# A two-layer graph network on one core: hardware loops against written-out programs of the five engines

## The chip, the cores and the metric

The kernel runs on one core of a Trainium2 chip. The metric is the device time of one execution in microseconds (us), as the median of the runs.

## What is computed

50,000 nodes of 128 features and 12,500 edges, in float32, pass two layers. Cut to what matters, the reference is:

```python
h = jnp.maximum(_layernorm(x, axis=-1), 0.0)
u = segment_sum(h[src], dst, N) + segment_sum(edge_attr, dst, N)
out = relu(u @ W1 + b1) @ W2 + b2 + h
x = x + layernorm(out) * gamma + beta
h = jnp.maximum(_layernorm(x, axis=-1), 0.0)
messages = silu(concat([h[src], edge_attr]) @ mw1 + mb1)
aggregated = segment_sum(messages, dst, N)
x = x + h + silu(concat([h, aggregated]) @ uw1 + ub1) @ uw2 + ub2
```

The edges come sorted by `dst`. Only nodes that are a `dst` need the aggregates; all other nodes are plain rows.

## The kernel before

**Tiles.** A group is 7 tiles of 128 rows (896 rows, `G = 7`). There are 14 groups of source nodes (gathered by `src`), 14 of destination nodes (gathered by `dst`) and 56 dense groups (all nodes in order). `plan` puts them into a line of 84 groups: 14 pairs of source and dense, 4 dense, 14 pairs of destination and dense, 24 dense.

**Ticks.** Each engine runs its own program, a function `step` that is called for one tick `s` after the other, from -3 up to 104. In tick `s` an engine works on several groups at once at different stages: DVE takes the statistics of group `s` (L1231), of the first layer's sum of group `s - 2` (L1259) and of the result of group `s - 4` (L1278), and between them the small steps of a chain that makes the reciprocal deviations (L1195 to L1217, 21 elements a partition). Its large additions are `V` (L1242, source groups only), the constant row (L1247), gamma (L1252), `Z` (L1274) and `Y` (L1297). ACT normalizes (L932, L959, L1011). PE transposes and multiplies, in a fixed order within a tick, with the window sums (L392, L394) and the aggregates (L1061) of destination groups ahead of the product for `Y` (L1086, L1090). POOL adds beta to the loaded rows (L832, once a tick, its first step), multiplies by gamma (L835), and issues 7 indirect DMAs for a source or destination group: gathers of rows (L846), slot writes (L869), slot reads (L885), and later the replacing of messages' rows (L904). SP issues all plain loads and stores.

**Stages.** Ticks 0 to 27 are the source stage, 32 to 59 the destination stage, 60 to 83 dense groups with the messages of the second layer from tick 64 on, and 87 to 104 the update of the destination nodes, which POOL scatters to the output (L545, L550).

**Order.** Nothing schedules at run time. Engines wait on semaphores for counts that follow from `s`. Where `s` is a number, the count is a constant. Where the tick is inside a hardware loop, `Tick.at` makes the count an expression of the loop's register, and the engine's sequencer computes it ahead of the wait. `plan` also returns the loops: ticks 12 to 23, 40 to 55, 68 to 75 and 93 to 100. `run` (L152 on) writes out the ticks ahead of each loop and makes one body of `BODY = 4` ticks for the loop itself, which then runs 3, 4, 2 and 2 times:

```python
with eng.Fori(0, (hi - lo) // BODY) as body:
    for u in range(BODY):
        step(Tick(lo + u, body, (hi - lo) // BODY))
```

The functions that `run` calls outside the ticks (`leaders_*`, `sums_*`) hold loops of their own inside an `If` that is not entered with these inputs.

Of the kernel before, what the change touches and what calls it, by code (L numbers as in the profile page):

```python
# [39 lines left out]
BODY = 4  # L40
# [8 lines left out]
def plan(n_edge_groups, n_dense_groups):  # L49

    first = [SRC, DENSE] * n_edge_groups
    gap = [DENSE] * 4
    second = [DST, DENSE] * n_edge_groups
    rest = [DENSE] * (n_dense_groups - 2 * n_edge_groups - 4)
    kinds = first + gap + second + rest
    lag, ahead = 8, 3
    loops = []
    start = 0
    for part in (first, gap, second, rest):
        lo, hi = start + lag + (BODY if start == 0 else 0), start + len(part) - ahead  # L60
        if part is rest:
            lo, hi = max(lo, start + 4 + 4), min(hi, start + 4 + n_edge_groups)
        if hi - lo >= 2 * BODY:
            lo += (start - lo) % BODY
            loops.append((lo, lo + (hi - lo) // BODY * BODY))
        start += len(part)
    upd = len(kinds) + 3
    lo = upd + 6
    loops.append((lo, lo + (upd + n_edge_groups - lo) // BODY * BODY))
    return kinds, loops, len(first), len(first + gap + second) + 4, upd  # L70


class Tick:
# [15 lines left out]
def gnn_program(nc, x, e, src_t, dst_t, prev_t, keys, after, ident, edge_no, edge_row, w1, b1, w2, b2, gamma, beta,  # L89
# [8 lines left out]
    assert D == P and NT % G == 0 and NG % 2 == 0  # L98

    kinds, loops, src_span, MSG0, UPD0 = plan(NG, ND)  # L100
    NQ = len(kinds)
    MEET = src_span + 1
# [1252 lines left out]
```

How the kernel before makes its waits and increments, by code:

```python
    def wait_x(eng, t, x_loaded, x_gathered, back=0):  # L128
        q = t.s - back
        if kinds[q] == DENSE:
            eng.wait_ge(x_loaded[q % 4], t.at(x_loads, back))
        else:
            eng.wait_ge(x_gathered[(count(q, SRC, DST) - 1) % 2], t.at(x_gathers, back))
# [282 lines left out]
        def update_sync(sp, t):  # L417
            i, n, there = update(t)
            if not there:
                return
            if n == 0:
                sp.wait_ge(mt_done, NG)
                sp.wait_ge(mm_done, NG)
                sp.wait_ge(eq_done, NG)
                sp.wait_ge(h_done, NQ)
                sp.wait_ge(x_beta, NQ)
                for k in range(2):
                    sp.wait_ge(msg_stored[k], 16 * (NG // 2))
            if n >= 2:
                sp.wait_ge(us_done, i - 1)
            window(sp, VG[n % 2], m_d, i * GR, up_in[n % 2])
            sp.dma_start(KR[n % 2][:], keys[bass.ds(i * GR, GR)].partition_broadcast(P)).then_inc(up_in[n % 2], 16)
            if n >= 4:
                sp.wait_ge(ut2_done, i - 3)
            sp.dma_start(UH[n % 4][:], group_rows(hd_d, i * GR)).then_inc(uh_in[n % 4], 16)
            if n >= 4:
                sp.wait_ge(uy_done, i - 3)
            sp.dma_start(MQ[n % 4][:], group_rows(zd_d, i * GR)).then_inc(uz_in[n % 4], 16)
# [5 lines left out]
        def update_vector(dve, t):  # L444
            i, n, there = update(t, 2)
            if there:
                dve.wait_ge(ut2_done, i + 1)
                if n == 0:
                    dve.wait_ge(qe_stored[0], 16 * (NG // 2))
```

## Time and profile before

| what | value |
|---|---|
| median of 3 runs | 1373.66 us (1369.39 to 1375.84) |
| span of the profiled execution | 1380.1 us, 19385 instructions |
| mean granted clock of TensorE | 0.831 |
| busy: DVE, POOL, PE, ACT | 84%, 71%, 68%, 64% |
| moved by DMA | 171.58 MB, mean 124 GB/s |

The profiled execution is a run of its own; its time is told by its span, which is 6.4 us above the median of the others. Shares of busy time are means over stages with different limits, so stretches are read apart. On DVE and POOL an instruction that waits for the port that the two share shows as a long instruction, not as idle time: DVE's small steps take 0.16 us, and up to 2.9 us where POOL is in the way.

### The profile page before, as it was taken

What the parts mean: (1) busy time and instruction counts of PE and PEld (TensorE: products, weight loads), DVE (VectorE), ACT (ScalarE), POOL (GpSimd) and SP (SyncE); (2) the same over time, 40 slices, a digit from 0 to 9 for tenths busy, and PEclk for the clock granted to TensorE, in tenths of its full rate; (3) what the DMA queues carried; (4) which work ended last, traced back from release to release, by engine and by line L of the source; (5) the groups of instructions that cost most, each with busy time, mean ns of one, the idle gap of its engine ahead of it and who ended that gap; (6) DMA issues with size and microseconds to landing.
All of it is one profiled execution on the core that took longest, in us unless ns stands there. A gap on an engine that the chain in (4) does not pass through costs nothing. (4 is left out here: it accounts for less than half of the span.)

```text
span 1380.1 us, 19385 instructions
## 1 busy us (share of the span) xinstructions
PE 941.0 (68%) x4673; PEld 640.6 (46%) x4673; DVE 1165.7 (84%) x3820; ACT 878.5 (64%) x1976; POOL 973.0 (71%) x928
## 2 busy tenths in 40 slices
PE   1235345544538888888788883558887876899990
PEld 1223233323326665565555652335564543477770
DVE  5868897898899979999999989999999999644540
ACT  1576677676676767786777866777877777422110
POOL 7888888888855876888878855468888722007775
PEclk9557766767679999999999996567999987899996
DMA  4533433433362223334223332244555420456740
GB/s 128 83 89 111 147 98 103 150 117 101 113 199 97 74 74 107 114 120 146 95 97 103 125 94 80 98 148 154 182 182 166 153 94 28 163 175 216 260 157 33
DMA packets 72496, 171.58 MB, mean 124 GB/s; under 512 B 19635, under 2 KB 26315, under 8 KB 72418
## 3 DMA queue, kind: packets, MB, share of 16 engines
q1 hardware_dynamic: 53602, 151.21, 33.8%
q0 software_dynamic: 18816, 19.51, 5.5%
q14 instruction: 51, 0.42, 0.1%
q8 instruction: 27, 0.44, 0.1%
HBM read 105.95 MB, written 71.03 MB: 128 GB/s over the span
## 5 line engine op out<-in xcount | busy, mean ns | idle before, releaser
L932 ACT ACTIVATE work<-x_in,minus_mean_rstd,rstd 128x128 f32<-128x128 f32 x588 | 235.1, 481 | 218.6 <-DVE minus_mean_rstd L1217 218.5
L846 POOL DMA_INDIRECT x_in<-in_x,gather_index x196 | 217.4, 1109 | 63.9 <-issue 63.6
L1131 PE MATMUL ps<-h1T,UW 128*128 128x512 f32 x224 | 146.3, 794 | 131.9 <-DVE h1T L1304 131.9
L1011 ACT ACTIVATE h<-x,minus_mean_rstd,rstd 128x128 f32<-128x128 f32 x588 | 234.6, 483 | 0.0
L959 ACT ACTIVATE work<-work,minus_mean_rstd,rstd 128x128 f32<-128x128 f32 x588 | 234.3, 481 | 0.0
L1231 DVE BATCH_NORM_STATS2 stats<-x_in 128x6 f32<-128x128 f32 x588 | 164.4, 282 | 54.5 <-DMA x_in<-in_x,gather_index 54.5
L832 POOL TENSOR_TENSOR x_beta<-x_in,beta_row 128x896 f32<-128x896 f32 x84 | 175.3, 2089 | 3.3 <-DVE x L1274 2.2
L1099 PE MATMUL ps<-ident,h 128*128 128x128 f32 x392 | 64.7, 315 | 149.3 <-ACT h L1011 149.0
L1259 DVE BATCH_NORM_STATS2 stats<-work 128x6 f32<-128x128 f32 x588 | 158.3, 282 | 0.0
L869 POOL DMA_INDIRECT slot_of_node_scratch<-map_value,map_index x98 | 128.6, 1312 | 27.8 <-issue 27.8
L835 POOL TENSOR_TENSOR work<-work,gamma_row 128x896 f32<-128x896 f32 x35 | 73.7, 2106 | 104.0 <-ACT work L959 104.0
L1131 PEld LDWEIGHTS ps<-h1T,UW 128*128 128x128 f32 x224 | 55.0, 265 | 194.8 <-DVE h1T L1304 144.8
L1048 PE MATMUL ps<-uT,W 128*128 128x512 f32 x224 | 106.2, 599 | 53.5 <-ACT hidden L945 27.4
L885 POOL DMA_INDIRECT map_value<-slot_of_node_scratch,map_index x98 | 104.3, 1064 | 29.0 <-issue 29.0
L1099 PEld LDWEIGHTS ps<-ident,h 128*128 128x128 f32 x392 | 52.8, 163 | 153.4 <-ACT h L1011 123.4
L1278 DVE BATCH_NORM_STATS2 stats<-x 128x6 f32<-128x128 f32 x588 | 120.4, 274 | 0.1
L385 DVE TENSOR_SCALAR equal<-key_row,key_col_group 128x128 f32<-128x128 int32 (+1 forms) x224 | 116.8, 598 | 2.1
L1086 PE MATMUL ps<-h,ident 128*128 128x512 f32 x224 | 116.6, 650 | 0.0
L550 POOL DMA_INDIRECT out<-msg_h,gather_index x98 | 96.0, 979 | 28.1 <-issue 27.2
L1090 PEld LDWEIGHTS ps<-UW,silu 128*128 128x128 f32 x784 | 106.0, 208 | 18.6 <-issue 6.7
L994 ACT ACTIVATE silu<-ps,UB 128x896 f32<-128x896 f32 x56 | 56.3, 1005 | 88.4 <-PE ps L1131 74.1
L1090 PE MATMUL ps<-UW,silu 128*128 128x128 f32 x784 | 104.6, 289 | 0.0
(115 smaller groups left out, 2148.3 us busy)
## 6 DMA issues: line engine op xcount, KB each, us to landing
x_in<-in_x SPq DMA_DIRECT2D x56, 448.0 KB, 3.9
out<-y SPq DMA_DIRECT2D x56, 448.0 KB, 4.4
key_row<-in_keys SPq DMA_DIRECT2D x28, 448.0 KB, 5.9
e_in<-in_e SPq DMA_DIRECT2D x14, 448.0 KB, 5.3
v_scratch<-v SPq DMA_DIRECT2D x14, 448.0 KB, 6.2
edge_part_scratch<-hidden SPq DMA_DIRECT2D x14, 448.0 KB, 6.2
h_src_scratch<-h SPq DMA_DIRECT2D x14, 448.0 KB, 7.0
v_window<-v_scratch SPq DMA_DIRECT2D x14, 448.0 KB, 4.9
```

The lines of the kernel that those rows point to most:

```text
L832: pool.tensor_tensor(XB[(s - 1) % 4][:], X[(s - 1) % 4][:], each(BT), ALU.add).then_inc(x_beta, 1)
L846: pool.indirect_dma_start(out=X[(s + 3) % 4][:, u, :], out_offset=None, in_=x, in_offset=bass.IndirectOffsetOnAxis(ap=IX[n % 2][:, u:u + 1 ...
L869: pool.indirect_dma_start(out=slot_d, out_offset=bass.IndirectOffsetOnAxis(ap=MX[n % 2][:, u:u + 1], axis=0), in_=MV[n % 2][:, u:u + 1], i ...
L932: ins = act.activation(W[s % 4][:, u, :], X[s % 4][:, u, :], ACT.Relu, bias=nb[:, 0, u:u + 1], scale=rs[:, 0, u:u + 1])
L959: ins = act.activation(W[(s - 2) % 4][:, u, :], W[(s - 2) % 4][:, u, :], ACT.Identity, bias=nb[:, 1, u:u + 1], scale=rs[:, 1, u:u + 1])
L1011: ins = act.activation(H1[q % 2][:, u, :], Z[q % 4][:, u, :], ACT.Relu, bias=nb[:, 2, u:u + 1], scale=rs[:, 2, u:u + 1])
L1090: ins = pe.matmul(PS[2][:, u * P:(u + 1) * P], S1[n % 2][:, u, :], U2[:], start=False, stop=True, skip_group_check=True)
L1099: ins = pe.transpose(PS[0][:, u * P:(u + 1) * P], H1[(s - 5) % 2][:, u, :], ID[:])
L1131: ins = pe.matmul(PS[0][:, lo:hi], UW[:, 0, :], flat(HT[number(s - 5) % 2])[:, lo:hi], start=True, stop=True)
L1231: stats = dve.bn_stats(ST[s % 2][:, 0, u, :], X[s % 4][:, u, :])
L1259: stats = dve.bn_stats(ST[s % 2][:, 1, u, :], W[(s - 2) % 4][:, u, :])
L1278: stats = dve.bn_stats(ST[s % 2][:, 2, u, :], Z[s % 4][:, u, :])
```

## The change

`plan` returns an empty list of loops, so `run` writes out all ticks for every engine. Nothing else changes: the instructions that compute, their order on each engine and what they wait for stay the same. Register arithmetic, loop counters and branches of the tick loops go. Lines after `plan` move up by 12.

```diff
     lag, ahead = 8, 3
-    loops = []
-    start = 0
-    for part in (first, gap, second, rest):
-        lo, hi = start + lag + (BODY if start == 0 else 0), start + len(part) - ahead
-        if part is rest:
-            lo, hi = max(lo, start + 4 + 4), min(hi, start + 4 + n_edge_groups)
-        if hi - lo >= 2 * BODY:
-            lo += (start - lo) % BODY
-            loops.append((lo, lo + (hi - lo) // BODY * BODY))
-        start += len(part)
     upd = len(kinds) + 3
-    lo = upd + 6
-    loops.append((lo, lo + (upd + n_edge_groups - lo) // BODY * BODY))
-    return kinds, loops, len(first), len(first + gap + second) + 4, upd
+    return kinds, [], len(first), len(first + gap + second) + 4, upd
```

DVE's program before, in the first tick of the first loop's body (ticks 12, 16 and 20, source groups), around the addition that makes `V`; REGISTER_ALU and ISA are the sequencer's instructions on registers:

```order
L1231 BN_STATS stats<-x_in 128x6
L1186 REGISTER_ALU
L1210 TENSOR_TENSOR chain<-chain 128x21 [waits chain_done]
L1236 REGISTER_ALU
L1239 ISA [waits h_done]
L1241 REGISTER_ALU [waits e_loaded_1]
L1242 TENSOR_TENSOR v<-work,e_in 128x896 [waits v_stored_1]
L1247 TENSOR_TENSOR work<-work,c_row 128x896
L1186 REGISTER_ALU
L1212 SCALAR_TENSOR_TENSOR chain<-chain 128x21 [waits chain_done]
L1251 REGISTER_ALU
L1252 TENSOR_TENSOR work<-work,gamma_row 128x896 [waits n_done]
```

The same place of DVE's program after the change, in tick 12 (and so in every source tick):

```order
L1219 BN_STATS stats<-x_in 128x6
L1198 TENSOR_TENSOR chain<-chain 128x21 [waits chain_done]
L1230 TENSOR_TENSOR v<-work,e_in 128x896 [waits v_stored_1,e_loaded_1,h_done]
L1235 TENSOR_TENSOR work<-work,c_row 128x896
L1200 SCALAR_TENSOR_TENSOR chain<-chain 128x21 [waits chain_done]
L1240 TENSOR_TENSOR work<-work,gamma_row 128x896 [waits n_done]
```

The register instructions are gone, three of them right ahead of the addition for `V`; the computing instructions and their waits are as they were.

POOL's program before, at the end of the first loop's body (its tick 15, 19 or 23) and the first tick after the loop:

```order
L839 COPY gather_index<-src_index 128x7
L841 REGISTER_ALU
L843 REGISTER_ALU [waits x_beta_done,h_done]
L406 TENSOR_TENSOR sink<-ones 1x1 [waits index_done]
L846 DMA x_in<-in_x,gather_index 128x128 x7
L164 REGISTER_ALU
L164 COMPARE_AND_BRANCH
L832 TENSOR_TENSOR x_beta<-x_in,beta_row 128x896 [waits z_done,x_loaded_3]
```

And after the change, where a gather tick meets the next tick:

```order
L827 COPY gather_index<-src_index 128x7
L394 TENSOR_TENSOR sink<-ones 1x1 [waits index_done,x_beta_done,h_done]
L834 DMA x_in<-in_x,gather_index 128x128 x7
L820 TENSOR_TENSOR x_beta<-x_in,beta_row 128x896 [waits z_done,x_loaded_3]
```

The counter and the branch are gone, and the seven gathers are followed by the next tick's addition.

## Rows read from the trace of the kernel before

**Rows 1.** Table of windows: stretch, then busy us of each engine (instructions).

```profile
core 0: us, PE busy (x) PEld busy (x) DVE busy (x) ACT busy (x) POOL busy (x), PEclk, DMA share, GB/s
209.30:262.90 53.60, 27.67 (x108) 17.45 (x108) 45.63 (x168) 37.91 (x92) 44.47 (x43) 0.66 0.40 120
...
423.80:544.00 120.20, 107.30 (x595) 75.52 (x595) 108.29 (x364) 89.16 (x195) 91.09 (x88) 0.97 0.31 99
544.00:659.70 115.70, 97.91 (x533) 67.78 (x533) 115.42 (x361) 86.96 (x193) 95.37 (x94) 0.94 0.34 114
659.70:775.80 116.10, 98.13 (x533) 67.81 (x534) 115.82 (x361) 87.02 (x193) 95.45 (x93) 0.94 0.34 113
775.80:831.50 55.70, 45.80 (x238) 30.64 (x238) 51.55 (x173) 43.55 (x98) 37.60 (x35) 0.94 0.26 83
931.00:1039.50 108.50, 89.77 (x430) 60.03 (x430) 106.67 (x333) 85.38 (x192) 90.22 (x84) 0.88 0.54 173
1039.50:1093.90 54.40, 43.81 (x224) 29.99 (x224) 54.33 (x167) 43.09 (x97) 46.08 (x42) 0.94 0.51 160
```

**Rows 2.** Timeline of POOL, one body of the first loop: start, duration, engine, line.

```profile
212.70 2.08 POOL L832 TENSOR_TENSOR x_beta<-x_in,beta_row 128x896 f32<-128x896 f32 x1
...
216.80 1.73 POOL L869 DMA_INDIRECT slot_of_node_scratch<-map_value,map_index  x1 [0.30 <-issue]
...
225.75 2.10 POOL L832 TENSOR_TENSOR x_beta<-x_in,beta_row 128x896 f32<-128x896 f32 x1
...
238.92 2.08 POOL L832 TENSOR_TENSOR x_beta<-x_in,beta_row 128x896 f32<-128x896 f32 x1
...
266.29 2.09 POOL L832 TENSOR_TENSOR x_beta<-x_in,beta_row 128x896 f32<-128x896 f32 x1
```

**Rows 3.** Timeline of POOL, update stage: first looped tick, first straight one, last.

```profile
1257.42 0.22 POOL L545 COPY gather_index<-leader_index 128x7 int32 x1
...
1332.10 0.20 POOL L545 COPY gather_index<-leader_index 128x7 int32<-128x7 int32 x1
...
1359.92 0.23 POOL L545 COPY gather_index<-leader_index 128x7 int32<-128x7 int32 x1
```

**Rows 4.** DMA queues with packets from 220 to 330 us, all of them.

```profile
q1 hardware_dynamic: 3799, 12.12, 33.8%
q0 software_dynamic: 1805, 1.85, 6.9%
```

**Rows 5.** Page, part 3, the queues that carry instructions: packets, MB, share.

```profile
q14 instruction: 51, 0.42, 0.1%
q8 instruction: 27, 0.44, 0.1%
```

**Rows 6.** Timeline of DVE around the addition for V, looped (216 us), straight (323 us).

```profile
216.56 1.09 DVE L1242 TENSOR_TENSOR v<-work,e_in 128x896 f32<-128x896 f32 x1
...
218.57 0.17 DVE L1212 SCALAR_TENSOR_TENSOR chain<-chain 128x21 f32<-128x21 f32 x1
...
323.60 1.08 DVE L1242 TENSOR_TENSOR v<-work,e_in 128x896 f32<-128x896 f32 x1
...
325.61 0.19 DVE L1212 SCALAR_TENSOR_TENSOR chain<-chain 128x21 f32<-128x21 f32 x1
```

**Rows 7.** Timeline of POOL in straight source ticks, one before and two behind the loop.

```profile
145.77 2.10 POOL L832 TENSOR_TENSOR x_beta<-x_in,beta_row 128x896 f32<-128x896 f32 x1
159.09 2.10 POOL L832 TENSOR_TENSOR x_beta<-x_in,beta_row 128x896 f32<-128x896 f32 x1
...
319.86 2.08 POOL L832 TENSOR_TENSOR x_beta<-x_in,beta_row 128x896 f32<-128x896 f32 x1
...
323.96 2.63 POOL L869 DMA_INDIRECT slot_of_node_scratch<-map_value,map_index  x1 [0.30 <-issue]
...
333.93 2.10 POOL L832 TENSOR_TENSOR x_beta<-x_in,beta_row 128x896 f32<-128x896 f32 x1
...
347.55 2.10 POOL L832 TENSOR_TENSOR x_beta<-x_in,beta_row 128x896 f32<-128x896 f32 x1
```

**Rows 8.** Timeline of DVE in straight destination ticks, an addition for Y.

```profile
516.39 1.09 DVE L1297 TENSOR_TENSOR y<-ps,x 128x896 f32<-128x896 f32 x1 [9.25 <-PE ps L1090]
```

## The prediction

> **What bounds the kernel now.** I read the page first, then stretches of the run laid against each other (tables of windows), then the timelines of POOL and DVE inside them, and last the queues that bring code. The trace has a control built in: 44 of the ticks run inside hardware loops (12 to 23, 40 to 55, 68 to 75, 93 to 100), the others are already written out. So each stage can be read in both forms.
>
> In the source stage (ticks 12 to 23) one loop body of 4 ticks takes 53.6 us, and DVE is busy for only 45.63 of them, ACT 37.91, PE 27.67 [rows 1]. POOL is the bound: its busy time is 44.47, and nearly all of the rest is the 0.30 us that stand before each of its 28 indirect DMAs as issue [rows 1, 2]. In the destination stage (ticks 40 to 55) DVE is busy for 115.42 of 115.7 us [rows 1]: DVE bounds, with its waits for the port that it shares with POOL counted as busy. The dense stage with the messages (68 to 75) is bound by DVE as well (106.67 of 108.5). The last stage is a row of scatters on POOL, about 9.3 us a tick [rows 3].
>
> **What the change removes.** On DVE the register additions ahead of the waits, on all engines the loop's counter, compare and branch. They are sequencer work. In the destination stage two bodies, with the entry and back edge in between, leave DVE idle for 115.7 - 115.42 = 0.28 us [rows 1]. That is 0.14 us a body, and no more can come back there. I take 0; the bounds are 0 and -11 bodies x 0.14 = -1.5 us.
>
> A back edge could also cost a fetch of code. From 220 to 330 us, some two bodies of the first loop with back edges of every engine, the queues q8 and q14 that carry instructions have no packet at all [rows 4]. The body stays where it was loaded, so a taken branch fetches nothing and its removal returns nothing. The Trainium skill (Runtime: NRT & Kernel Launch, Instruction fetch mechanics) says that a taken branch to a target outside the two resident pages forces a fetch before execution goes on, and names this as a reason to unroll; by that rule the sum would be lower, by the rows it is not. The time of it stands below as a rival.
>
> **What it adds: code to fetch.** Before, the program text holds 77 ticks' worth (105 - 44 + 16 in the four bodies), and 51 + 27 = 78 instruction packets bring it [rows 5]. Written out it is 105 ticks, so about 78 x 105/77 = 106 packets, 28 more. q8 and q14 took 0.1% each of 16 engines' span, 2 x 22.1 us, or 0.57 us a packet. The cost if each new packet stalled the bounding engine for all of that is 28 x 0.57 = 16 us. The near row is straight code with fetches in it: 1039.5 to 1093.9 takes 54.4 us for 4 ticks, the loop just before 108.5 for 8, or 54.25 for 4 [rows 1]. So I take 0, and keep 16 as the bound. The cover is that each engine works from code loaded ahead; if it went, the stall would show on DVE or POOL with no releaser.
>
> **What it moves: DVE's phase against POOL.** Here straight and looped code differ in the trace. In the first source tick of each body DVE has three sequencer instructions right ahead of its `V` addition (L1236, L1239, L1241), which the change removes. There the addition starts at 216.56, and POOL's second slot write at 216.80, 0.24 us after it. That write takes 1.73 us and is over at 218.53, at the boundary between DVE's L1247 and L1252, where the small L1212 stands (218.57) [rows 2, 6]. In straight code the addition starts at 323.60, the write at 323.96, 0.36 after it: the write misses the boundary at 325.61 and takes 2.63 us, behind the next 1.08 us addition too [rows 6, 7]. The gap of 0.1 us in DVE's issue decides over 0.9 us of POOL. POOL's tick, from one x_beta addition to the next, is 225.75 - 212.70 = 13.05 us in the first place of the body and 333.93 - 319.86 = 14.07 us straight [rows 2, 7]. POOL bounds this stage, so that is time of the kernel.
>
> Per body POOL needs 266.29 - 212.70 = 53.59 us [rows 2], 26.80 for a pair of ticks. A straight pair is 14.07 + 13.62 = 27.69 (319.86 to 347.55); another straight gather tick took 159.09 - 145.77 = 13.32 [rows 7], so I take the gather tick at 13.5 and the pair at 27.57. Six pairs: 6 x (27.57 - 26.80) = +4.6 us. The bounds are 0 (the new code falls into the short phase by itself) and 6 x (27.69 - 26.80) = +5.3.
>
> Destination stage, 8 pairs in loops: (115.7 + 116.1)/8 = 28.98 us. Straight code gives two values: 120.2/4 = 30.05 for ticks 32 to 39, and 55.7/2 = 27.85 for ticks 56 to 59 [rows 1]. They lie on both sides, the first with a stall in it, the second with POOL's gathers already ending. I take 0, with bounds 8 x 1.07 = +8.6 and 8 x -1.13 = -9.0.
>
> Dense stage, 4 pairs in a loop: 27.13 against 27.2 straight [rows 1], +0.3 us. Scatters: eight looped ones take (1332.10 - 1257.42)/8 = 9.34 us, straight ones (1359.92 - 1332.10)/3 = 9.27 [rows 3]: 0, bounds -0.5 and 0. SP, ACT and PE lose register work too; none of them bounds a stage, and where DVE bounds it, its 0.28 us of idle time leave no room for a load that came late.
>
> **Sum.** 4.6 + 0.3 = +4.9 us. The profiled execution spans 1380.1 us, 6.4 above the median of 1373.66 that is shown, and the three runs lie 6.5 us apart. So its span would become 1385.0, and the median 1378.6. A measurement of this kernel can tell about 0.5%, 6.9 us, from no change: faster means under 1366.8, slower over 1380.5.
>
> **Rivals.**
> - *The destination stage goes at the pace of its straight ticks (slower).* At 516.39 DVE had stood idle 9.25 us for PE's y product [rows 8], while the looped ticks show 0.28 us idle in 8. PE works off a fixed order, with the window's sums and the aggregates ahead of that product. One such stall in each 8 ticks gives the 30.05 us pace; it decides once PE falls behind DVE's `Y` addition. For it: it happened in straight code only. Against: it came in the run-up of the stage. Time: 1378.6 + 8.6 = 1387.2.
> - *Fetches stall the engines (slower).* 1378.6 + 16 = 1394.6. Against it is the straight dense stage with its unchanged pace.
> - *The stage settles the other way (faster).* The shifted start avoids the 9.25 us, and pairs go at 27.85: 1378.6 - 9.25 - 9.0 = 1360.4. For it: two straight pairs ran so. Against: gathers were missing from the second of them.
> - *The branches do cost.* Seven back edges are taken on each engine (2, 3, 1, 1). If each waited for one packet of code, the change would save 7 x 0.57 = 4.0 us, and without the phase effect the time would be 1369.7. The Trainium skill's rule on taken branches (the page above) would make it so. With that rule the trace does not agree: no packet in 110 us of looping [rows 4].
>
> **How the numbers follow.** Forecast 0.45 (1378.6, own range 1372 to 1385: 0.30 same, 0.15 slower), slow destination stage 0.22 (0.20 slower), fetches 0.08 (slower), settling the other way 0.15 (0.13 faster, 0.02 same), branches 0.10 (0.08 same, 0.02 faster). Together faster 0.15, same 0.42, slower 0.43. The range leaves out the fetch case and most of the fast one: 1366 to 1391; it takes in the bounds of the destination stage on the slow side.
>
> **What would show it.** Right: POOL's slot ticks in the source stage all at 14.05 us, second slot writes at 2.62 us throughout, body times of 4 source ticks at 55.1 instead of 53.6; DVE idle unchanged in the destination stage; some 106 instruction packets. Wrong: slot ticks that still alternate with 13.05 (the loops did not cause them), waits of DVE on PE of 5 us or more between 544 and 780 us (first rival), idle time of DVE or POOL without a releaser (fetches), or pairs of the destination stage under 28.5 us (faster case).

## The result and the profile after

| | kernel before | changed kernel |
|---|---|---|
| median of 10 runs | 1375.46 us (1369.39 to 1378.54) | 1380.95 us (1377.40 to 1385.88) |
| profiled execution, its span | 1380.1 us | 1379.2 us (its time: 1381.01 us) |

The ratio is 1.0042, with a 95% interval from 1.0024 to 1.0059: slower, by 5.5 us, and inside the 0.5% that count as no change here. The profiled execution of before lies above all ten timed runs of that kernel, so the two spans side by side hide the loss. Stages have to be compared one by one. Some of them differ between executions as well: behind the first chain step of tick 88, DVE's last one of that line, the profile of before still runs for 189.4 us and that of after for 184.9, where the ten experiments read 184.1 to 188.2. First the page of after, its span and the queues that bring code:

```profile
span 1379.2 us, 17691 instructions
...
q8 instruction: 39, 0.64, 0.2%
q14 instruction: 65, 0.53, 0.2%
```

1694 instructions are gone from the trace, and 104 packets bring the code instead of 78 [rows 5]. Next, windows of after, at the same ticks as [rows 1] in its order, and at the end the whole source stage and the whole destination stage (stretch, busy us of PE, PEld, DVE, ACT, POOL, TensorE's clock, DMA share, GB/s):

```profile
209.50:263.30 53.80, 24.90 (x108) 16.56 (x108) 45.83 (x168) 37.96 (x91) 44.58 (x43) 0.72 0.39 120
425.80:542.80 117.00, 104.10 (x595) 73.05 (x596) 108.29 (x364) 89.17 (x195) 92.03 (x88) 1.00 0.31 102
542.80:659.70 116.90, 95.13 (x533) 66.72 (x534) 116.22 (x361) 86.87 (x193) 95.82 (x92) 0.97 0.34 113
659.70:778.90 119.20, 99.48 (x533) 68.69 (x534) 116.73 (x361) 87.26 (x193) 99.73 (x94) 0.93 0.33 111
778.90:834.10 55.20, 45.55 (x238) 30.59 (x238) 52.13 (x172) 43.47 (x98) 39.53 (x36) 0.94 0.26 84
933.60:1042.50 108.90, 86.84 (x430) 58.91 (x430) 108.76 (x334) 85.49 (x192) 92.16 (x84) 0.91 0.54 172
...
154.45:318.40 163.95, 77.54 (x324) 50.29 (x324) 137.59 (x500) 113.74 (x271) 136.29 (x127) 0.72 0.39 118
...
542.80:778.90 236.10, 194.62 (x1065) 135.40 (x1066) 232.95 (x721) 174.13 (x385) 195.55 (x185) 0.95 0.34 112
```

The same two stages of the kernel before:

```profile
155.70:316.40 160.70, 82.91 (x324) 53.19 (x324) 136.89 (x499) 113.67 (x271) 133.30 (x127) 0.68 0.40 121
...
544.00:775.80 231.80, 196.04 (x1065) 135.60 (x1065) 231.24 (x721) 173.98 (x385) 190.82 (x186) 0.94 0.34 114
```

The source stage (ticks 12 to 23) went from 160.7 to 164.0 us, the destination stage (40 to 55) from 231.8 to 236.1, and the ticks between them that lead up to the latter (32 to 39) from 120.2 to 117.0. In both stages POOL's busy time grew by about as much as the stage: 3.0 of 3.3 us, and 4.7 of 4.3.

**Source stage.** POOL in after, a tick with slot writes from one x_beta addition to the next, then a tick with gathers:

```profile
239.36 2.09 POOL L820 TENSOR_TENSOR x_beta<-x_in,beta_row 128x896 f32<-128x896 f32 x1
...
243.47 2.62 POOL L857 DMA_INDIRECT slot_of_node_scratch<-map_value,map_index  x1 [0.30 <-issue]
...
253.41 2.10 POOL L820 TENSOR_TENSOR x_beta<-x_in,beta_row 128x896 f32<-128x896 f32 x1
...
266.73 2.09 POOL L820 TENSOR_TENSOR x_beta<-x_in,beta_row 128x896 f32<-128x896 f32 x1
```

And DVE beside it, with the addition for `V` and the small step that follows the next addition:

```profile
243.12 1.08 DVE L1230 TENSOR_TENSOR v<-work,e_in 128x896 f32<-128x896 f32 x1
...
245.12 0.18 DVE L1200 SCALAR_TENSOR_TENSOR chain<-chain 128x21 f32<-128x21 f32 x1
```

The slot tick takes 253.41 - 239.36 = 14.05 us, the gather tick 13.32. The second write comes 0.35 us after the `V` addition, misses the boundary between DVE's additions at 245.12 and takes 2.62 us: the picture of the straight ticks [rows 6, 7] now stands inside the former loop. Of the six slot ticks of the stage five take 14.03 to 14.07 us and one 13.23; in before three of the six take 13.03 to 13.05.

**The run-up.** At the place of [rows 8] DVE's wait is shorter in after:

```profile
515.25 1.09 DVE L1285 TENSOR_TENSOR y<-ps,x 128x896 f32<-128x896 f32 x1 [6.04 <-PE ps L1078]
```

PE was late there because of its clock. The aggregates in both kernels, first a window and a timeline row of before, then of after:

```profile
500.40:507.80 7.40, 7.40 (x33) 5.84 (x32) 6.71 (x32) 6.46 (x15) 5.94 (x5) 0.54 0.39 145
...
502.08 7.40 PE L1061 MATMUL ps<-W,hidden 128*128 128x128 f32 x42
```

```profile
503.30:508.40 5.10, 5.10 (x45) 5.01 (x45) 5.07 (x23) 5.10 (x12) 4.11 (x4) 1.00 0.44 167
...
503.39 4.96 PE L1049 MATMUL ps<-W,hidden 128*128 128x128 f32 x42
```

The granted clock was 0.54 in the one stretch (near the level of 1.2 GHz) and 1.00 in the other (2.4 GHz). Ahead of both it was 1.00, with PE busy for 4.70 of the last 7.40 us in before and for 7.61 of the last 10.30 in after. The same 42 products took 7.40 us at the one clock and 4.96 at the other; these 2.4 us lie within the wait that is shorter by 3.2, and that wait is the 3.2 us by which this stretch shrank. Whether the change causes that is asked below.

**Destination stage.** POOL's groups in before, in the 16 ticks (count, busy us, mean ns of one, idle us before them and what ended it):

```profile
L885 POOL DMA_INDIRECT map_value<-slot_of_node_scratch,map_index x58 | 60.0, 1035 | 16.5 <-issue 16.5
L846 POOL DMA_INDIRECT x_in<-in_x,gather_index x56 | 59.4, 1060 | 18.6 <-issue 18.6
...
L835 POOL TENSOR_TENSOR work<-work,gamma_row 128x896 f32<-128x896 f32 x8 | 16.7, 2086 | 4.4 <-ACT work L959 4.4
```

And in after:

```profile
L873 POOL DMA_INDIRECT map_value<-slot_of_node_scratch,map_index x57 | 62.9, 1103 | 20.1 <-issue 20.1
L834 POOL DMA_INDIRECT x_in<-in_x,gather_index x56 | 59.3, 1058 | 17.8 <-issue 17.2 <-DVE x L1262 0.6
...
L823 POOL TENSOR_TENSOR work<-work,gamma_row 128x896 f32<-128x896 f32 x8 | 16.6, 2077 | 0.0
```

In before POOL has 4.4 us of slack in the stage, a wait for ACT. In after that slack is gone: the slot reads cost 3.6 us more of issue time and 2.9 us more of busy time, and of waits for another engine POOL's rows keep the 0.6 us on DVE. POOL bounds the stage now. The 3.6 us are two things. The first of the seven reads stood 0.15 us behind the step before it, and stands 0.47 behind it now, in each of the 8 rows of reads. And once, in tick 47, POOL pauses for 1.79 us between two reads where 0.30 is the rule:

```profile
652.09 1.07 POOL L873 DMA_INDIRECT map_value<-slot_of_node_scratch,map_index  x1 [0.47 <-issue]
654.95 1.00 POOL L873 DMA_INDIRECT map_value<-slot_of_node_scratch,map_index  x1 [1.79 <-issue]
```

The same pause stands at the same read in all seven kernels of this case in which POOL's destination ticks are written out, and in none of the five in which they are looped. No instruction packet moves during it, so it isn't shown to be a fetch, and its cause is open. DVE shows nearly the same busy share in both, because its locks for the shared port count as busy; only their places moved. DVE's groups in before:

```profile
L385 DVE TENSOR_SCALAR equal<-key_row,key_col_group 128x256 f32<-128x256 int32 (+1 forms) x64 | 56.2, 963 | 0.3
...
L1195 DVE TENSOR_TENSOR chain<-stats 128x21 f32<-128x21 f32 x16 | 19.6, 1223 | 0.0
...
L1212 DVE SCALAR_TENSOR_TENSOR chain<-chain 128x21 f32<-128x21 f32 x48 | 10.4, 217 | 0.0
```

and in after:

```profile
L1200 DVE SCALAR_TENSOR_TENSOR chain<-chain 128x21 f32<-128x21 f32 x48 | 40.4, 842 | 0.0
L1183 DVE TENSOR_TENSOR chain<-stats 128x21 f32<-128x21 f32 x16 | 32.3, 2017 | 0.0
...
L373 DVE TENSOR_SCALAR equal<-key_row,key_col_group 128x256 f32<-128x256 int32 (+1 forms) x64 | 17.6, 356 | 1.1
```

A step on 21 elements with a mean of 842 ns is a step that stands in front of the port (a single one of L1195 took 6.20 us in before, at 558.47, so 2.9 us is not the most that such a step can take). The equality tiles fell from 963 to 356 ns and the chain took over their waiting. The Trainium skill (SBUF — State Buffer, SBUF: two separate sides) describes the pair of ports that DVE and GpSimd share as an exclusive lock, held for a whole instruction, with the other engine blocked; the 2.62 us write and these moved waits agree with it.

### The profile page after: what moved, and what is told of

It reads as the page before. It is cut to its first block and busy times, and to the rows that moved or that the text cites. A ratio compares the mean times of both kernels' runs of the same rounds, so it can differ in the third digit from the quotient of the medians.

```text
span 1379.2 us, 17691 instructions
## 1 busy us (share of the span) xinstructions
PE 924.1 (67%) x4673; PEld 632.1 (46%) x4673; DVE 1171.1 (85%) x3820; ACT 878.6 (64%) x1976; POOL 984.9 (71%) x928
## 5 line engine op out<-in xcount | busy, mean ns | idle before, releaser
L1119 PEld LDWEIGHTS ps<-h1T,UW 128*128 128x128 f32 x224 | 54.6, 263 | 200.8 <-DVE h1T L1292 151.5
L873 POOL DMA_INDIRECT map_value<-slot_of_node_scratch,map_index x98 | 109.1, 1114 | 33.0 <-issue 33.0
L1074 PE MATMUL ps<-h,ident 128*128 128x512 f32 x224 | 111.8, 627 | 0.0
L1078 PEld LDWEIGHTS ps<-UW,silu 128*128 128x128 f32 x784 | 102.5, 202 | 17.6 <-issue 4.8
L1200 DVE SCALAR_TENSOR_TENSOR chain<-chain 128x21 f32<-128x21 f32 x264 | 109.4, 414 | 0.4
L1078 PE MATMUL ps<-UW,silu 128*128 128x128 f32 x784 | 101.6, 284 | 0.0
```

Source lines behind the costliest of these rows:

```text
L1078: ins = pe.matmul(PS[2][:, u * P:(u + 1) * P], S1[n % 2][:, u, :], U2[:], start=False, stop=True, skip_group_check=True)
L1119: ins = pe.matmul(PS[0][:, lo:hi], UW[:, 0, :], flat(HT[number(s - 5) % 2])[:, lo:hi], start=True, stop=True)
```

## The experiments

Times are medians beside the kernel before on the same chip, as a ratio with its 95% interval. The stage columns are us of one profiled execution of each kernel, from DVE's first chain step (L1195, L1183 after) of one tick to that of another.

| kernel | ratio | start to 12 | 12 to 23 | 32 to 39 | 40 to 55 |
|---|---|---|---|---|---|
| before | | 155.7 | 160.8 | 120.2 | 231.9 |
| after | 1.0042 [1.0024, 1.0059] | 154.4 | 164.0 | 117.0 | 236.1 |
| e1, DVE alone keeps its loops | 1.0024 [1.0002, 1.0047] | 153.5 | 161.1 | 120.2 | 232.5 |
| e2, DVE alone written out | 1.0017 [0.9999, 1.0036] | 151.5 | 163.9 | 116.7 | 231.9 |
| e3, only the source loop | 1.0019 [0.9998, 1.0041] | 153.4 | 160.7 | 120.2 | 232.2 |
| e4, only the destination loop | 1.0010 [0.9993, 1.0028] | 153.0 | 164.0 | 117.4 | 231.7 |
| e5, after + waits in 3 ticks | 1.0027 [1.0008, 1.0046] | 153.1 | 160.9 | 117.0 | 236.3 |
| e6, after + waits in all source ticks | 0.9937 [0.9915, 0.9958] | 150.6 | 157.4 | 117.0 | 236.0 |
| e7, after again | 1.0035 [1.0012, 1.0059] | 153.8 | 164.3 | 117.0 | 235.5 |
| e8, after + instructions on ACT | 1.0077 [1.0048, 1.0107] | 152.6 | 163.9 | 117.3 | 235.8 |
| e9, POOL alone, destination loop | 0.9995 [0.9979, 1.0012] | 153.2 | 164.3 | 120.5 | 232.2 |
| e10, waits + destination loop | 0.9909 [0.9885, 0.9933] | 149.9 | 157.6 | 117.0 | 231.8 |

**e1 and e2: whose loops matter.** From the kernel before. In e1 SP, POOL, ACT and PE are written out and DVE keeps its loops; in e2 it is the other way round.

```diff
-            run(pool, step, -3, TICKS, loops)
+            run(pool, step, -3, TICKS, [])
```

> Hardware loops on DVE alone, the four other engines written out. Phase theory (DVE's register instructions ahead of its V addition shift it by 0.1 us against POOL): the source stage is as before the change, POOL's slot ticks alternate 13.05 and 14.05 us, 12 source ticks take about 160.7 us and not 164; the time is about that of the kernel before (ratio 0.998 to 1.002). Fetch theory (the cost is the code that PE, ACT, SP and POOL now fetch): most of the change's +0.4% stays, as about 24 of the 26 new instruction packets are other engines' or stay half; ratio 1.003 or more. Destination stage: if DVE's loop sets its pace too, 16 ticks take 232 us, else 236.

> The mirror of it: loops on SP, POOL, ACT and PE, DVE written out. Phase theory: the source stage as after the change, slot ticks nearly all 14.05 us, 12 source ticks about 164 us, ratio to the kernel before about 1.002 to 1.005. Fetch theory: ratio under 1.002, since most new packets are gone.

Measured: the source stage is long (163.9) where DVE alone is written out and short (161.1) where DVE alone is looped. So this stage's loss in the profile comes from DVE's program and from no other engine's. The packets say the same of fetching: e1 has 97 of them and the short stage, e2 has 85 and the long one. The two ratios add up to 1.0041, the change's 1.0042, but each by itself is near the edge of what can be told from 1. Time and stages don't agree for e1: the stages of its profile are those of before, and its median is 1.0024. The profiled run took 1372.63 us and e1's median is 1376.03, so that profile need not stand for the others.

**e3 and e4: which loops matter.** `plan` returns only the first loop, or only the second.

```diff
-    return kinds, loops, len(first), len(first + gap + second) + 4, upd
+    return kinds, loops[:1], len(first), len(first + gap + second) + 4, upd
```

> Only the loop over ticks 12 to 23 is kept, on all engines. Phase theory: 12 source ticks take 160.7 us as before; the destination stage goes as after the change (about 236 us for its 16 ticks), so the ratio to the kernel before is about 1.002, half of the change. Fetch theory: a quarter of the packets comes back, ratio about 1.003.

> Only the loop over ticks 40 to 55 is kept, on all engines. If the destination stage's 4.3 us in the two profiles belong to the loop: its 16 ticks take 232 us with the pattern of 29.7 and 28.35 us pairs, and the ratio is about 1.002 (the source stage's 3.3 us stay). If they are chance of the two executions: 16 ticks take 236 us, and the ratio is that of the change, 1.004. Fetch theory: the body is the longest code, 13 packets fewer, ratio about 1.002 as well.

Measured: the source stage follows its own loop (160.7 with it, 164.0 without). e4's destination stage with its loop takes 231.7, where after and e7 take 236.1 and 235.5; but e3 and e1, in which POOL's program is written out there, also show 232.2 and 232.5. These came behind the long run-up (120.2), so straight code has two paces there, and one profile of each kernel doesn't give the cause (e3's is of its fastest run, 1366.73 us at a median of 1373.33). That is what e6, e9 and e10 are for.

**e5 and e6: the phase alone.** Nothing is looped, and DVE gets `wait_ge` on a semaphore that has long been satisfied, ahead of the `V` addition. The four calls become two instructions. In e5 they stand in ticks 12, 16 and 20 only, where the loop had its three register instructions; in e6 the condition is `True`.

```diff
                     if is_kind(s - 2, SRC):
                         dve.wait_ge(e_loaded[n % 2], t.at(ring, 2))
+                        if 12 <= s < 24 and s % 4 == 0:
+                            for _ in range(4):
+                                dve.wait_ge(ready, 1)
```

> The written-out kernel with two more wait instructions of DVE (four waits for a long finished semaphore) ahead of the V addition, in ticks 12, 16 and 20 alone, the places where the loop had its register instructions. Phase theory: V starts about 0.2 us after the small step before it instead of 0.08, POOL's slot ticks 10, 14 and 18 go from 14.05 to 13.05 us, and 12 source ticks take 160.8 us as with the loop, not 164.0. Fetch theory or any other work of the loops: nothing changes, 164.0 us.

> The same two wait instructions ahead of every V addition. Phase theory: all slot ticks take 13.05 us and the gather ticks 13.2, so 12 source ticks take about 6 x 26.2 = 157.5 us, 6.5 less than written out and 3 less than looped, and the stage before tick 12 gains as well; if nothing gives it back, the ratio to the kernel before is about 0.997. If the alternation comes from something else (tile parity, the queue's rings), 164 us stay.

Measured: e5 gives the looped stage back to 0.1 us (160.9) with no loop in it, and its slot ticks read 13.05, 14.03, 13.05, 14.02, 13.06, 14.04. e6 makes all of them short. Its windows, source stage and destination stage:

```profile
150.60:308.00 157.40, 82.03 (x324) 52.88 (x324) 137.62 (x499) 113.76 (x271) 129.74 (x127) 0.70 0.40 123
530.00:766.00 236.00, 192.06 (x1065) 134.32 (x1065) 234.63 (x722) 174.06 (x385) 196.38 (x184) 0.96 0.33 112
```

and a tick of it on DVE and on POOL:

```profile
235.35 1.09 DVE L1233 TENSOR_TENSOR v<-work,e_in 128x896 f32<-128x896 f32 x1
```

```profile
235.57 1.73 POOL L857 DMA_INDIRECT slot_of_node_scratch<-map_value,map_index  x1 [0.30 <-issue]
```

The gap is 0.22 us and the write takes 1.73. DVE does more, POOL's busy time in the stage falls from 136.29 to 129.74, and the stage from 164.0 to 157.4. With the ticks ahead of it and the next eight, e6 reaches tick 32 at 413.0 us where e7, the change without the waits, does at 425.6. The 12.6 us agree with the 0.9937 against 1.0035 (13.5 us). So the phase is shown as the cause of the stage's length, both ways. e5 against e7 should show 3.2 us in the timed medians and shows 0.0008, 1.1 us, with intervals wider than the difference: there the time can't confirm the stage. e6 against e7 is clear: their intervals lie apart.

**e7 and e8: the change again, and the cost of more code.** e7 is the changed kernel unaltered. e8 adds 60 `wait_ge` to each tick of ACT, in its program after the change; they become 30 instructions.

```diff
+                for _ in range(60):
+                    act.wait_ge(ready, 1)
                 if 0 <= s < NQ + 4:
```

> The changed kernel once more, for a second profile and its ratio on this chip. Source stage 164.0 us, ratio 1.002 to 1.006. If the 236.1 us of the destination stage belong to the change they come again; if they are chance they lie anywhere in 231 to 237, and likewise the messages' stage in 107 to 109.

> The written-out kernel with 30 more wait instructions a tick at the head of ACT's step (60 waits for a long finished semaphore), some 25 more instruction packets, as many as the change added. Fetch theory: at 0.57 us a packet on the path it costs up to 14 us more than the changed kernel. Phase theory, with code loaded ahead: ACT waits for DVE's chain at that place for 3.6 us a tick anyway in the source stage, so the source stage stays at 164 us and the time within 0.3% of the changed kernel; where ACT had no slack, in the destination stage, 1.5 us a tick of issue could show as ACT's own lateness, without idle time at fetches.

Measured: 65 packets on q14 became 90, nearly the number that the change added in all (26), and the source and destination stages of the profile stayed at 163.9 and 235.8. Yet the timed median is 5.5 us above e7's (1383.67 against 1378.13). The trace has 20872 instructions, 3181 more than after, which came with those packets, and no run separates the two. So 5.5 us is what both cost together, with intervals that overlap (1.0048 to 1.0107 and 1.0012 to 1.0059), and not the price of 25 packets; in the two stages nothing of it is found.

**e9: POOL's destination loop alone.** From the kernel before: every engine written out, POOL looped over ticks 40 to 55.

```diff
-            run(pool, step, -3, TICKS, loops)
+            run(pool, step, -3, TICKS, loops[1:2])
```

> All written out, but POOL runs ticks 40 to 55 as its loop. The destination stage took 235.5 to 236.3 us in the five profiles with all of it written out and a short run-up, and 231.7 and 231.9 in the two where POOL was looped with the same run-up. Theory: POOL's looped slot-read tick issues its first indirect DMA 0.15 us after the step before it and not 0.47, and that decides whether DVE's stalls sit at the equality tiles (28.9 us a pair) or at the chain (29.25 us). Then 16 ticks take 232 us here. Rival: PE's or DVE's own loop does it, then 236 us. Source stage 164 us either way.

Measured: 0.9995, no slower than before although its source stage is the long one (164.3). POOL's groups in its destination stage:

```profile
L885 POOL DMA_INDIRECT map_value<-slot_of_node_scratch,map_index x58 | 61.3, 1056 | 16.5 <-issue 16.5
...
L835 POOL TENSOR_TENSOR work<-work,gamma_row 128x896 f32<-128x896 f32 x8 | 16.7, 2091 | 0.5 <-ACT work L959 0.5
```

The issue time ahead of the slot reads is 16.5 us here, and the same in the four others in which POOL is looped (before, e2, e4, e10); in the seven in which POOL is written out it is 20.1 (after, e5, e7, e8), 19.8 (e3, e6) and 19.5 (e1). The wait for ACT is down to 0.5, so POOL bounds this stage too. But its 232.2 us don't settle the question: the run-up was the long one, and behind that e1 and e3 go at 232.5 and 232.2 with POOL written out. What e9 shows, it shows by its time. It differs from the changed kernel in POOL's loop over this stage alone, and its interval (0.9979 to 1.0012) lies wholly below that of the change (1.0024 to 1.0059); it touches that of e7 (1.0012 to 1.0059). So over many executions POOL's loop alone takes the change's loss back. One thing in it doesn't fit: the source stage's 3.2 us are 0.0023 of the whole, and e9, with the long source stage, doesn't lose them against before. How much of them reaches the kernel's time is open.

The long run-up has a tick of 19.37 us on DVE and the same slow row of aggregates:

```profile
503.46 7.41 PE L1061 MATMUL ps<-W,hidden 128*128 128x128 f32 x42
```

All four long run-ups of the table have such a row: 7.40 us in before and 7.41 in e9, and one group earlier 6.93 in e1 and 7.50 in e3. In the eight short ones every row of 42 takes 4.96. So a dip of the clock goes with the long run-up in all twelve profiles. Up to tick 39 e9's program is that of the change, so the dip can come with the change too; and it stayed away in e5 behind a short source stage. Whether the change makes it rarer, one profile of each kernel can't tell.

**e10: both together.** The kernel before with the four waits in all source ticks and with `loops[1:2]`.

> Both gains together: the two extra wait instructions ahead of every V addition, and ticks 40 to 55 as loops on all engines. If they add, the source stage takes 157.5 us, the destination stage 232 us, and the ratio to the kernel before is about 0.991; if the changed entry into the destination stage brings the slower pace in spite of the loop, 236 us and 0.994 as with the waits alone.

Measured: 1359.63 us, 0.9909, faster than both kernels of this case. Its stages:

```profile
149.90:307.40 157.50, 85.85 (x324) 54.91 (x324) 136.96 (x499) 113.70 (x271) 129.83 (x127) 0.67 0.41 123
413.30:530.30 117.00, 105.53 (x595) 73.84 (x596) 108.19 (x364) 89.29 (x195) 91.16 (x88) 0.99 0.30 101
530.30:762.10 231.80, 191.63 (x1065) 133.90 (x1066) 231.15 (x722) 173.97 (x385) 194.84 (x187) 0.96 0.34 114
```

e10 and e6 enter the destination stage alike, after 117.0 us and at 530 us, and differ in its loop alone: 231.8 against 236.0, and 3.8 us by the ratios (0.0028), whose intervals overlap. e4 against e7 gives 0.0025, or 3.4 us. So behind a short run-up the destination stage's loss belongs to the loop's absence: 235.5 to 236.3 us in the five kernels with POOL written out (after, e5 to e8), 231.7 to 231.9 in the three with POOL looped (e2, e4, e10; in e2 DVE was not). Behind a long run-up both forms take 231.9 to 232.5. Run-up and stage together, ticks 32 to 55, take 348.6 to 349.1 us in e2, e4 and e10 and 352.1 to 353.3 in the other nine, before among them (352.1). In these profiles a dip of the clock and a straight POOL program cost nearly the same, and having both costs no more than one.

## Why the prediction was right, and where it was not

The time came 2.4 us above the forecast of 1378.6, inside the range. The sum behind it was right in total (+4.9 forecast, +5.5 measured) and not in its terms: one stage was put too high and another at nothing, so that the totals agree is in part luck.

- **Source stage, +4.6 forecast.** The mechanism is the one described: DVE 0.1 us earlier, the second write at 2.62 us, slot ticks at 14.05. e5 and e6 show it by moving only that. The size was +3.2 us (163.9 to 164.3 in six kernels with straight source ticks on DVE, 160.7 to 161.1 in the four with the phase of the loop). Two of the three stretches of four ticks take the 55.1 us that were forecast (154.45 to 209.53 and 263.30 to 318.40), the one between them 53.8, since one of its slot ticks stays at 13.2. The term had let every slot tick lengthen.
- **Destination stage, 0 forecast.** This step failed. It measured +4.2 us (231.9 to 236.1), inside the bounds of -9.0 and +8.6. The prediction read DVE's 115.42 of 115.7 us as "DVE bounds", although it had said that port waits count as busy. In the sum of POOL's own rows there were 4.4 us of slack in 231.8, and the written-out form takes more than that out of it: 3.6 us of issue before the slot reads and 2.9 us of longer reads. The issue alone doesn't make the slow pace, as e1 and e3 have it (19.5 and 19.8 us) at 232.5 and 232.2 us; POOL's busy time is 191.6 and 190.9 us there and 194.6 to 196.4 in the five slow ones. So the longer waits for the port are part of it, and what brings them is argued and not shown.
- **The first rival** (a stall on PE for `Y` in each 8 ticks) did not happen: DVE's idle time before `Y` in the stage is 1.8 us in all. The stage got slower by another mechanism. The 9.25 us of [rows 8], on which the rival and the fast case stood, was a dip of TensorE's clock. In the profiled execution of the change it is absent, which returned 3.2 us; e9, which is the change up to tick 39, has it.
- **Dense stage, +0.3 forecast:** 108.5 to 108.9 us in these two profiles. The same stage reads from 107.1 to 111.0 in the others, so a term of 0.3 can't be tested.
- **Fetches, 0 forecast:** 104 packets for the 106 worked out. Idle time without a releaser is 0.2 us on DVE over the whole run, 0 before. On POOL, which was the other place where a fetch was to show, it is the one pause of 1.79 us, with no packet in it. e8 leaves room for a few us over the whole run.
- **Branches:** two of the four loops stood in the stages that got longer, with five of the seven back edges, so their removal returned nothing there that shows. The Trainium skill (Runtime: NRT & Kernel Launch, Instruction fetch mechanics) names the fetch on a taken branch, where the target lies outside the two resident pages, as a reason to unroll. No run here shows such a fetch: in e10's loop no instruction packet moves from 600 to 762 us. So the rival's step from that rule to these branches was the weak one.

What stays open: why POOL's first slot read is issued sooner in the looped form, which only the rows show, and why the one pause comes; why straight code found the 232 us pace in e1 and e3, behind a long run-up; what makes the clock fall in some executions; and the share of ACT's packets and of its instructions in e8. Of the change's 5.5 us the two stages explain 7.4 in the profiles, from which the run-up takes 3.2 back, and some 4.5 in the timed pairs (1.1 from e5 and e7, 3.4 from e4 and e7; in both pairs the intervals overlap). The rest is within what runs of one kernel differ by.

## What to carry to other kernels

Where two engines share a port, a busy share near 100% doesn't say who bounds: add up the other engine's work and its issue gaps, and look for its slack. Before an unrolling is costed by what it removes, look where the removed sequencer instructions stand, since they also set when the next long instruction takes the port. A couple of satisfied waits can be worth more than the loop: two ahead of each of the 14 `V` additions took the written-out kernel from 1.0035 to 0.9937 of the kernel before. And one profile of each kernel isn't enough where stages have two paces.

## What the hardware showed beyond that

- DVE's addition issued 0.13 us later (0.22 us ahead of POOL's write and not 0.35) shortens that write from 2.62 to 1.73 us, and each slot tick by 1.0 us.
- For the slot reads the loop body was the quicker form for POOL: before some 57 of them it lost 16.5 us to issue looped, in five kernels, and 19.5 to 20.1 written out, in seven. In the dense stage it was the other way round: the first gather of a row (L904) stood 0.48 to 0.50 us behind the step before it in four of eight looped ticks of before, and 0.15 in all eight of after.
- The granted clock fell in the run-up of four of twelve profiled executions (0.54 in before, 42 aggregates in 7.40 us) and not in the others (4.96 us), and the stretch took 120.2 to 120.5 us with it and 116.7 to 117.4 without.
